# State-space heads and gates by feature: gated rows that need no transpose

### What is the reference?

```python
proj = einsum('bsd,od->bso', h, in_proj_w)          # gate | hid, B, C | dt
hBC = silu(causal_conv(hBC, conv_w, conv_b))
dt = softplus(dt + dt_bias); A = -exp(A_log)
L = exp(segsum(A * dt))                              # per head, causal, 128 x 128
M = einsum('bcihn,bcjhn->bcijh', C, B) * L
y = einsum('bcijh,bcjhp->bcihp', M, hid * dt) + Dp * hid
yg = y * silu(gate)
yg = yg * rsqrt(mean(yg * yg over the 1024 features of a group) + 1e-5)
out = einsum('bsd,od->bso', yg * gnorm_w, out_proj_w)
x = x + out
```

### What does the change do?

- The head products are formed by feature: the 64 columns of `hid` of a head are the stationary operand, the mixing matrix of 128 tokens moves. Even heads write to partitions 0 to 63 of `ps_w`, odd ones to 64 to 127. `hid` is scaled by `dt` in place.
- The gates are formed by feature: pieces of 128 gate weights are stationary, two sequences (256 tokens) move (`take_gate` on ScalarE follows), in eight portions of two pieces. The order of portions in the queues changes, and the first ones come behind the transposes of the hidden tiles.
- The skip term is taken from `xT`, the convolved features kept for all tokens, with one scalar for each partition: four VectorE instructions for a step instead of one, and no GpSimd multiplication.
- The gated rows are by feature already: the four transposes go, `yT_hi` and `yT_lo` come from `yg` and have two buffers each.
- The squares are kept by feature, added by GpSimd over the tiles of a group, and summed over the partitions by a matmul with a column of ones.
- `bT` and `cT` lie in `hid`; the products of B and C come two tiles earlier; both segment buffers lie in one tile, in other partitions; the last addition into `X` has a place of its own (`add_output`). In `mamba_input`, before the groups, GpSimd's additions to `X` wait for all of `h`.

The diff, cut to its core:

```diff
-        act_t = sb("mb_act", [P, B, P])
-        bT, cT = (sb("mb_" + n, [P, B, P]) for n in ("bT", "cT"))
+
+        xT = sb("mb_xT", [P, FH, T])
         hid = sb("mb_hid", [P, B, FB])
...
+                def sum_squares(g, hf, b):
 
                     m = (2 * g + hf) * B + b
-                    pool.wait_ge(s_hdt, m + 1)
-                    rows = hid[:, b, :].rearrange("p (h d) -> p h d", d=PH)
-                    nc.gpsimd.tensor_tensor(rows, rows, over(skip_now[:], 2, PH), ALU.mult).then_inc(s_skip, 1)
+                    pool.wait_ge(s_sq, m + 1)
+                    nc.gpsimd.tensor_tensor(squares[:, 0:2, :], squares[:, 0:2, :], squares[:, 2:4, :], ALU.add).then_inc(s_pair, 1)
+                    pool.wait_ge(s_pair, m + 1)
+                    if hf == 0:
+                        pool.wait_ge(s_sum, g * B)
+                        nc.gpsimd.tensor_tensor(sq_sum[:, b, :], squares[:, 0, :], squares[:, 1, :], ALU.add).then_inc(s_quad, 1)
+                    else:
+                        nc.gpsimd.tensor_tensor(squares[:, 0, :], squares[:, 0, :], squares[:, 1, :], ALU.add).then_inc(s_fold, 1)
+                        pool.wait_ge(s_fold, g * B + b + 1)
+                        pool.wait_ge(s_quad, m - B + 1)
+                        nc.gpsimd.tensor_tensor(sq_sum[:, b, :], sq_sum[:, b, :], squares[:, 0, :], ALU.add).then_inc(s_quad, 1)
+
+                def root_mean_square(g, b):
+
+                    pool.wait_ge(s_msq, g * B + b + 1)
+                    nc.gpsimd.tensor_tensor(rms[:, b:b + 1], rms[:, b:b + 1], power[:], ALU.pow).then_inc(s_rms, 1)
...
-                def gates(g, hf, b):
-                    m = (2 * g + hf) * B + b
-                    if b == 0:
+                def gates(g, hf, q):
+
+                    n = (2 * g + hf) * B + q
+                    if q == 0:
                         pe.wait_ge(s_wlo, g * NW + at[("g", hf * FH + FH - 1)] + 1)
-                    if b < 2:
-                        pe.wait_ge(s_px, 2 * (g * NT + tiles[hf][-1]) + b + 1)
-                    pe.wait_ge(s_gate, m - 1 if b else (2 * g + hf) * B)
-                    for c in range(KT):
-                        tok = slice(b * P, (b + 1) * P)
-                        last = three_products(nc, ps_x[b % 2][:], h_hi[:, c, tok], h_lo[:, c, tok], wg_hi[:, c], wg_lo[:, c],
-                                              c == 0, c == KT - 1)
+                    if q < 2:
+                        pe.wait_ge(s_px, 2 * (g * NT + tiles[hf][-1]) + q + 1)
+                    pe.wait_ge(s_gate, n - 1 if q else (2 * g + hf) * B)
+                    tok = slice(q // 2 * 2 * P, (q // 2 + 1) * 2 * P)
+                    for i in range(2):
+                        j = 2 * (q % 2) + i
+                        for c in range(KT):
+                            last = three_products(nc, ps_x[q % 2][:, i * 2 * P:(i + 1) * 2 * P], wg_hi[:, c, j * P:(j + 1) * P],
+                                                  wg_lo[:, c, j * P:(j + 1) * P], h_hi[:, c, tok], h_lo[:, c, tok],
+                                                  c == 0, c == KT - 1)
                     last.then_inc(s_gx, 1)
...
-                        cols = slice(j * PH, (j + 1) * PH)
-                        last = nc.tensor.matmul(ps_w[b % 2][:, cols], mix[b % 2][:, j, :], hdt[:, cols], start=True, stop=True)
+                        rows = slice(j % 2 * PH, (j % 2 + 1) * PH)
+                        last = nc.tensor.matmul(ps_w[b % 2][rows, j // 2 * P:(j // 2 + 1) * P], hid[:, b, j * PH:(j + 1) * PH],
+                                                mix[b % 2][:, j, :], start=True, stop=True)
                     last.then_inc(s_y, 1)
 
-                def turn_gated(m):
-                    pe.wait_ge(s_yg, m + 1)
-                    pe.wait_ge(s_ylo, m)
-                    for j in range(FH):
-                        last = nc.tensor.transpose(ps_t[:, j, :], yg[:, j * P:(j + 1) * P], ident[:])
-                    last.then_inc(s_yT, 1)
-
-                def output(m):
+                def output(m, b):
                     pe.wait_ge(s_ylo, m + 1)
                     pe.wait_ge(s_part, m)
                     for j in range(FH):
-                        last = three_products(nc, ps_o[:], yT_hi[:, j, :], yT_lo[:, j, :], wo_hi[:, j, :], wo_lo[:, j, :],
-                                              j == 0, j == FH - 1)
+                        last = three_products(nc, ps_o[:], yT_hi[b % 2][:, j, :], yT_lo[b % 2][:, j, :], wo_hi[:, j, :],
+                                              wo_lo[:, j, :], j == 0, j == FH - 1)
                     last.then_inc(s_out, 1)
+
+                def squares_of_tokens(g, b):
+                    pe.wait_ge(s_quad, (2 * g + 1) * B + b + 1)
+                    pe.wait_ge(s_msq, g * B + b)
+                    if b == 0:
+                        pe.wait_ge(s_cbm, 2 * g + 2)
+                    nc.tensor.matmul(ps_t[:, 0, b:b + 1], sq_sum[:, b, :], ones, start=True, stop=True).then_inc(s_sum, 1)
...
-                            if f == first and half == 0 and ends_last:
-                                turn_gated(u * B - 1)
                             project(g, f, half, hf)
                             if f == first and half == 0 and ends_last:
-                                output(u * B - 1)
+                                output(u * B - 1, B - 1)
+                                if hf == 0:
+                                    squares_of_tokens(g - 1, B - 1)
+                            if hf == 0 and f in (2, 3) and half == 0:
+                                state_products(g, f - 2)
                             if f - 1 >= 2 and f > first:
                                 turn_hidden(g, f - 1, half, hf)
-                        if hf == 0 and f >= final - 1:
-                            state_products(g, f - final + 1)
+                    turn_hidden(g, final, 0, hf)
                     gates(g, hf, 0)
-                    turn_hidden(g, final, 0, hf)
+                    turn_hidden(g, final, 1, hf)
                     gates(g, hf, 1)
-                    turn_hidden(g, final, 1, hf)
-                    gates(g, hf, 2)
                     if first_of_all and hf == 0:
                         pe.wait_ge(s_hid, 2 * FH)
                         sum_steps()
                     decay_sums(g, hf, 0)
+                    gates(g, hf, 2)
                     for b in range(B):
+                        if b + 1 < B:
+                            decay_sums(g, hf, b + 1)
+                        heads(g, hf, b)
                         if b + 3 < B:
                             gates(g, hf, b + 3)
                         if b >= 1:
-                            turn_gated(u * B + b - 1)
-                        if b + 1 < B:
-                            decay_sums(g, hf, b + 1)
-                        heads(g, hf, b)
-                        if b >= 1:
-                            output(u * B + b - 1)
+                            output(u * B + b - 1, b - 1)
+                            if hf == 1:
+                                squares_of_tokens(g, b - 1)
...
-                def take_gate(m, b):
-                    act.wait_ge(s_gx, m + 1)
-                    act.wait_ge(s_yg, m - 2 if b >= 2 else m - b)
-                    nc.scalar.activation(gate[b % 3][:], ps_x[b % 2][:], ACT.Silu).then_inc(s_gate, 1)
+                def take_gate(u, q):
+                    act.wait_ge(s_gx, u * B + q + 1)
+                    if q >= 4:
+                        act.wait_ge(s_yg, u * B + q // 2 * 2 - 2)
+                    else:
+                        act.wait_ge(s_yg, u * B)
+                    nc.scalar.activation(gate[q // 2 % 2][:, q % 2 * 2:q % 2 * 2 + 2, :],
+                                         ps_x[q % 2][:].rearrange("p (j t) -> p j t", t=2 * P), ACT.Silu).then_inc(s_gate, 1)
 
                 def exponentials(m, b):
...
-                    dve.wait_ge(s_y, m)
                     rows = hid[:, b, :].rearrange("p (h d) -> p h d", d=PH)
-                    nc.vector.tensor_tensor(hdt[:].rearrange("p (h d) -> p h d", d=PH), rows, over(dt[:, b, heads_of], 2, PH),
-                                            ALU.mult).then_inc(s_hdt, 1)
+                    nc.vector.tensor_tensor(rows, rows, over(dt[:, b, heads_of], 2, PH), ALU.mult).then_inc(s_hdt, 1)
...
-                def split_gated(m):
+                def split_gated(m, b):
                     dve.wait_ge(s_yhi, m + 1)
-                    dve.wait_ge(s_out, m)
-                    nc.vector.tensor_tensor(yT_lo[:], ps_t[:], yT_hi[:].bitcast(F32), ALU.subtract).then_inc(s_ylo, 1)
-
-                def gated(m, b):
+                    nc.vector.tensor_tensor(yT_lo[b % 2][:], yg[:], yT_hi[b % 2][:].bitcast(F32), ALU.subtract).then_inc(s_ylo, 1)
+
+                def gated(g, hf, b):
+                    m = (2 * g + hf) * B + b
                     dve.wait_ge(s_y, m + 1)
-                    dve.wait_ge(s_skip, m + 1)
```

(157 more changed lines are left out.)

42 lines of the change are left out of this document (16 added, 26 removed).

### What does the profiler show before the change?

The page is one execution under the profiler, slowest core; times in us unless marked ns, Lnnn a source line. Parts: engine busy times, 40 slices in busy tenths (PEclk is TensorE's granted clock), DMA queues, the critical chain, the costliest instruction groups (busy, mean ns, idle before and its releaser), DMA issues. The chain is left out here.

```text
span 3737.5 us, 57730 instructions
## 1 busy us (share of the span) xinstructions
PE 3426.4 (92%) x18924; PEld 2853.2 (76%) x18924; DVE 2386.0 (64%) x3760; ACT 2026.4 (54%) x4236; POOL 774.4 (21%) x740
## 2 busy tenths in 40 slices
PE   4799999999999999999979999998489899999995
PEld 3588777777777787777867888887467678888884
DVE  5567556666565665666666777776766566666665
ACT  4466666666676666765654444443156444444441
POOL 3111120111211112111123333331211022222221
PEclk9899999999999999999989999999699899999998
DMA  2111100111010111011111100100100010100001
GB/s 65 53 37 42 37 21 26 37 42 37 27 31 26 43 37 32 26 31 37 37 64 31 46 29 30 40 29 4 49 1 0 17 42 29 46 30 29 29 12 43
DMA packets 112301, 123.93 MB, mean 33 GB/s; under 512 B 10261, under 2 KB 68010, under 8 KB 111994
## 3 DMA queue, kind: packets, MB, share of 16 engines
q1 hardware_dynamic: 111994, 120.04, 10.5%
HBM read 113.72 MB, written 6.29 MB: 32 GB/s over the span
## 5 line engine op out<-in xcount | busy, mean ns | idle before, releaser
L1536 POOL TENSOR_TENSOR mb_hid<-mb_hid,mb_skip_now 128x512 f32<-128x512 f32 x128 | 220.6, 1723 | 1473.9 <-DVE mb_hdt L1922 1473.9
L1904 DVE SCALAR_TENSOR_TENSOR mb_conv<-mb_padded,mb_conv_w,mb_conv 128x512 f32<-128x512 f32 x480 | 372.0, 776 | 167.6 <-ACT mb_conv L1760 140.8
L1650 PEld LDWEIGHTS mb_ps_w<-mb_hdt,mb_mix 128*128 128x128 f32 x2048 | 242.4, 194 | 68.6 <-issue 53.8
L210 PE MATMUL mb_ps_x<-mb_h_hi,mb_wx_hi 128*128 128x512 f32 x640 | 270.4, 422 | 23.4 <-DVE mb_wx_lo L1892 23.4
L1650 PE MATMUL mb_ps_w<-mb_hdt,mb_mix 128*128 128x64 f32 x2048 | 259.5, 281 | 24.3 <-DVE mb_mix L1966 24.3
L757 ACT ACTIVATE xa_probs<-xa_masked,xa_negmax 128x128 f32<-128x128 f32 x512 | 199.6, 391 | 115.7 <-DVE xa_negmax L878 115.7
L212 PE MATMUL mb_ps_x<-mb_h_hi,mb_wx_lo 128*128 128x512 f32 x640 | 258.6, 404 | 0.0
L211 PE MATMUL mb_ps_x<-mb_h_lo,mb_wx_hi 128*128 128x512 f32 x640 | 256.5, 401 | 0.0
L750 ACT ACTIVATE xa_o_hi<-xa_ps_o 128x512 fp32r<-128x512 f32 x128 | 76.6, 598 | 331.9 <-PE xa_ps_o L212 331.9
L1966 DVE TENSOR_TENSOR mb_mix<-mb_mix,mb_cb 128x1024 f32<-128x1024 f32 x128 | 170.4, 1331 | 103.0 <-ACT mb_mix L1791 100.6
L210 PE MATMUL mb_ps_x<-mb_wg_hi,mb_h_hi 128*128 128x512 f32 x512 | 218.4, 427 | 0.0
(11 more groups left out here) (368 smaller groups left out, 9264.7 us busy)
## 6 DMA issues: line engine op xcount, KB each, us to landing
mb_raw_x<-L_attn_in_proj_w SPq DMA_DIRECT2D x80, 256.0 KB, 2.9
mb_raw_g<-L_attn_in_proj_w SPq DMA_DIRECT2D x64, 256.0 KB, 2.8
mb_raw_o<-L_attn_out_proj_w SPq DMA_DIRECT2D x64, 256.0 KB, 3.6
xa_raw_a<-L_xattn_wq SPq DMA_DIRECT2D x8, 1024.0 KB
xa_raw_a<-L_xattn_wo SPq DMA_DIRECT2D x8, 1024.0 KB, 5.1
xa_raw_a<-L_xattn_Wq SPq DMA_DIRECT2D x8, 1024.0 KB
xa_raw_a<-L_xattn_Wo SPq DMA_DIRECT2D x8, 1024.0 KB, 5.3
mb_segment<-mb_sum_rows SPq DMA_DIRECT2D x256, 8.0 KB
```

The costliest lines, as they stand in the source:

```text
L210: nc.tensor.matmul(dst, a_hi, b_hi, start=first, stop=False)
L1536: nc.gpsimd.tensor_tensor(rows, rows, over(skip_now[:], 2, PH), ALU.mult).then_inc(s_skip, 1)
L1650: last = nc.tensor.matmul(ps_w[b % 2][:, cols], mix[b % 2][:, j, :], hdt[:, cols], start=True, stop=True)
L1904: nc.vector.scalar_tensor_tensor(out=conv[:, part, :], in0=padded[:, part, j:j + P], scalar=taps[j], in1=conv[:, part, :], op0=ALU.mult, o ...
```

### How fast was the old version?

| | |
|---|---|
| time, median of 3 | 3734.77 us (3734.05 to 3735.48) |
| profiled execution: its time, its span | 3739.28 us, 3737.5 us |
| busy in the span: TensorE, VectorE, ScalarE, GpSimd | 3426.4, 2386.0, 2026.4, 774.4 us |
| busy between 200 and 1900 us: TensorE, VectorE, ScalarE, GpSimd | 1635.25, 1050.21, 1120.31, 280.65 us |
| granted TensorE clock, span; 200 to 1900 us | 0.959; 0.98 of full speed |
| head products | 2048 matmul records, 281 ns each, started about 0.115 us apart |
| idle time of TensorE before the head products | 24.3 us, released by VectorE's `mix` |

### What was expected?

TensorE was taken to bound the layer, a loop the 48 steps without gates: 3735 - 106 - 24 + 13 (matmuls for squares) + 8 = 3626 us, taken as 3635 because VectorE gets busier; range 3595 to 3720.

### What happened to the run time?

Change in run time: +0.35%.

The changed kernel takes 3747.26 us (median of 10 executions), the kernel before 3735.12 us in the same sessions: a ratio of 1.0035, interval 1.0023 to 1.0046. It is slower by 12 us, where 100 us less was forecast. The profiled execution has a span of 3748.1 us.

What follows compares the result with a forecast made beforehand.

Steps and rivals of the forecast that it cites:

- the transposes and the head products: On TensorE each step: dropping four transposes and their switch saves 0.53 us; overlapping array halves cut heads from 2.0 to 1.15.
- in the 80 steps with gates all of it counts: TensorE's savings less 0.06 us for the gates' matmuls shorten each step with gates by 1.3 us, together 106 us.
- VectorE's loop limits the 48 steps without gates: From VectorE's first addition to next head products 3.83 us; loop becomes 5.3 us, gaining 0.5 us a step, 24 in all.
- the earlier transposes of the last hidden tile: The last hidden tile, turned earlier, costs about 0.5 us of waiting at each of 16 half groups: 8 us.
- The rival that was named: Column halves don't overlap, loop passes 6.3 us in more steps, VectorE and GpSimd slow each other: near 3765 us; slower 0.11.
- The four additions: In VectorE's loop, four short additions replace one of 0.69 us, adding an estimated 0.35 us.

### Why was the prediction wrong?

**The main cause.** (A half group has 8 steps, 0 to 7, one for each sequence.) The change frees TensorE from about as much work in a step as forecast, but its order of the queues stops TensorE twice in every half group, and the granted clock falls behind such stops. Of the two stops, the costlier is the gate portion that ScalarE takes behind the exponentials of sequence 4: TensorE waits 3.10 us for it, 43.3 us in 14 half groups, and behind one such stop it ran 5.5 us at a granted clock of 0.50. In the 16 half groups a step of 7.5 to 7.7 us takes 12.1 to 13.5 us, which is 82 us in all: about 50 us of waiting (16 times 3.1) and about 32 us of slower matmuls. With only ScalarE's order changed, to one gate portion in each of the steps 2 to 5, the kernel took 3690.3 us instead of 3747.26; with the first transposes of the last hidden tile put back behind the first gates as well, 3646.87 us, against 3736.92 us of the kernel before in the same sessions. The change is 2.4% faster with these two orders and 0.35% slower without.

**Right in size: the transposes and the head products.** The forecast took 0.53 us a step for the four transposes and expected 1.15 us for the head products, if two halves of the array's columns overlap. The head products take 1.09 us in place of 2.00. The Trainium skill, page "TensorEngine Tiling (Array Packing)", section "Key Properties", says that different tiles can load weights and multiply in parallel. The trace agrees for the segment sums, whose two bands of rows let four matmuls of 512 columns pass in 0.66 us, where they start 0.23 us apart elsewhere; for column halves no run here shows it. Matmuls of 512 and 256 columns start 0.23 and 0.12 us apart one after another, so 128 columns would need about 0.06 us each without any overlap, an estimate, and the records of the head products start 0.055 us apart (32 more of them took 1.75 us). The old form with 64 moving columns took 0.115 us each; its 2048 weight loads of 128 columns cover 242.4 us, 0.118 us each, and the new ones of 64 columns 110.6 us, 0.054 us each, so the loads may have set the pace. No run separates the two. The size came true, and the reason given for it, overlapping halves, is not shown. Steps with gates and output fell from 8.67 to 7.50 to 7.65 us, where 1.3 us less was forecast: 1.0 to 1.2 came.

**Wrong: that in the 80 steps with gates all of it counts.** The sum weighed work of TensorE and VectorE's loop, and took for granted that every gate portion would be taken in time. The order of the queues says otherwise: ScalarE takes no portion in step 2 and two in step 3, and these behind the exponentials of the next sequence, whose segment sums stand just ahead of the head products in TensorE's queue. Relu and exponential (1.03 and 1.06 us), table load (1.28) and gate (about 0.55) are a chain of some 3.9 us from the segment sums' end, against 1.09 us of head products. The faster head products made the uncovered part longer: the gates started 4.20 us behind the start of the head products, and 4.19 us behind it when these took 2.84 us. With the 2.00 us of the kernel before the stop would have been about 2.2 us, an estimate.

**Wrong: that a wait costs its own length.** The forecast had no term for the clock. The kernel that computes the head products of step 3 three times over, and throws two away, took 3695.67 us: 52 us less than the changed kernel. The gates start no sooner in it; they run at full clock, and the step falls from 12.1 to 13.5 us to 10.7 to 10.8, 31 us of the 52. The Trainium skill, page "TensorE: Matmul & The Clock Gate", section "What's actually happening", says that the throttled state is the default and activity releases it; the trace agrees: in the step looked at, the granted clock was 0.50 behind an idle time of 3.10 us and 1.00 again for the last of the output products, with TensorE busy in between. The length of the stop alone does not decide: in that step of the repeated head products it was 1.00 behind 1.35 us, but with the gate portions taken earlier it was 0.50 for 2.9 us behind a stop of 1.49 us. Which short stops are hit stays open.

**Wrong: that VectorE's loop limits the 48 steps without gates.** The forecast read 3.83 us from VectorE's first addition to the next head products as the limit of a step of 5.86 us, and gave such steps 0.5 us. TensorE has no idle time in that step. Steps of 5.9 and 6.3 us fell to 4.8, more than forecast, but the last step of a half group, forecast to gain as well, grew from 5.2 or 5.3 us to 5.5 and 6.0. It grew further, to 6.2 and 6.7 to 7.2 us, where ScalarE took the gates one at a time and loaded its tables more often.

**Mis-sized: the earlier transposes of the last hidden tile.** Set at 0.5 us of waiting for each half group, 8 us in all, they wait 1.9 us each (27.1 us in 14), and putting them back, on top of the earlier gate portions, gave 43 us. About half of the 43 is more than the wait; the granted clock between 154 and 1940 us rose from 0.96 to 0.97 with it, so a part may be the clock's, but how much was not isolated.

**The rival that was named** (the column halves don't overlap, VectorE's loop grows, VectorE and GpSimd slow each other, 3765 us) came within 18 us of the measured time and was wrong in cause. Whether the halves overlap is not shown, but the head products did fall, to 1.09 us. The four additions take 1.12 us, close to the 1.04 estimated, and with one addition in their place the kernel still took 3740.29 us. With the two orders mended, 3646.87 us lies 12 us above the 3635 that was forecast. That nearness is in part luck, as steps without gates gained more than forecast and the last ones lost.

**Open.** At the start of a group the changed kernel shows idle time of TensorE that the profile puts down to nothing that it records ("issue"): 23.0 us in 12 stops against 6.1 us in 6 before. It stayed with both orders mended (20.9 us) and was 10.0 us in the kernel with the repeated head products. Its cause wasn't tried.

### What carries over to other kernels?

When a change makes one engine's work shorter, list for each of its waits what the engine that answers has ahead in its own queue, and how long that takes from the event that starts it: the shortened work was the cover. A stop of some us on TensorE can cost its length and slower matmuls behind it; here one of 3.1 us cost 4.5 to 6.0. Where a portion of work with a lag can be taken one step earlier, try that order first, and look at whether it costs table loads.

### What did the runs show of the hardware?

- Head products of 128 moving columns and 64 weight columns, alternating between the lower and upper half of the output partitions: 16 records in 1.09 us, 48 in 2.84 us, 0.059 us each on average, where full-width ones of 64 moving columns started about 0.12 us apart. That is the pace of 256 columns in 0.12 us, so it shows fast short matmuls, and no overlap of the halves.
- 256-column matmuls start 0.12 us apart at a granted clock of 1.00 and 0.21 us apart at 0.50. The clock was 0.50 behind stops of 3.10 and 1.49 us, and 1.00 behind one of 1.35 us. Work that is thrown away, put into the stop, made the kernel 52 us faster.
- Four VectorE instructions of 128 columns with one PSUM operand and a scalar take 1.12 us together, where one such instruction of 512 columns takes 0.75 us and one plain addition of 512 columns 0.69 us.
